# Expert outputs of the first layer scattered into eight zeroed regions instead of added into the residual rows

## What was changed

The expert outputs are no longer added into residual_rows. Each of the eight experts has a region of its own in device memory, 6000 rows of 128 values. In the attention stage ScalarE's DMA queue stores zeros over all the regions (64 stores of 384 KB, eight for each batch). In the expert stage the scatters write plainly into the region of their expert, and no expert waits for the one before. SyncE loads the residual rows (all batches) early in the stage. A piece is one batch of one region, 125 x 768 values; 52 pieces (six regions, and half of the seventh) are loaded in the expert stage, the even ones from SyncE's queue and the odd ones from ScalarE's, into a ring of 12 buffers, and VectorE adds each to resid, up to four after each group. The weights of experts 2 to 7 are loaded from ScalarE's queue instead of SyncE's. The other 12 pieces are loaded by SyncE into a ring of four, and VectorE adds them in the second layer, ahead of the statistics of their batch. The waits of the second layer for the residual loads are gone.

```diff
...
@@ -42,6 +42,10 @@
 ROW_W1 = HIDDEN + HIDDEN // 128
 F_TILES = HIDDEN // 128
 SLOT_TILES = CAPACITY // 128
+REGION_OF = (0, 1, 2, 3, 4, 5, 6, 7)
+REGIONS = max(REGION_OF) + 1
+LATE_RING = 4
+EARLY_BATCHES = 4
 SEARCH_BITS = 30
 SEARCHES = SEARCH_BITS // 2
 CHUNK_BITS, CAPACITY_BITS = CHUNKS.bit_length() - 1, CAPACITY.bit_length() - 1
@@ -72,13 +76,37 @@
     T.tile_table = ctx.enter_context(nc.sbuf_tensor("tile_table", [1, 2, MAX_TILES], I32))
     T.again = ctx.enter_context(nc.sbuf_tensor("rows_taken_again", [128, MAX_TILES], F32))
     T.blanks_stored = ctx.enter_context(nc.semaphore("blanks_stored"))
-    T.h3_loaded = [ctx.enter_context(nc.semaphore(f"h3_loaded_{n}")) for n in range(3)]
+    T.addend = [ctx.enter_context(nc.sbuf_tensor(f"addend_{n}", [TILE, TILES, D], F32)) for n in range(LATE_RING)]
+    T.addend_loaded = [ctx.enter_context(nc.semaphore(f"addend_loaded_{n}")) for n in range(LATE_RING)]
+    T.late_added = ctx.enter_context(nc.semaphore("late_added"))
     return T
-def load_residual(sp, T, rows, n, semaphore):
-    sp.dma_start(T.resid[:, n * TILES:(n + 1) * TILES, :],
-                 rows[n * SEQ:(n + 1) * SEQ, :].rearrange("(p i) d -> p i d", i=TILES)).then_inc(semaphore, 16)
+def in_batch(rows, n):
+
+    return rows[n * SEQ:(n + 1) * SEQ, :].rearrange("(p i) d -> p i d", i=TILES)
+
+
+def completed(region):
+
+    return max(e for e in range(EXPERTS) if REGION_OF[e] == region)
+
+
+def early_pieces():
+
+    return [(r, n) for r in range(REGIONS - 2) for n in range(BATCH)] + [(REGIONS - 2, n) for n in range(EARLY_BATCHES)]
+
+
+def late_pieces():
+
+    return [(r, n) for n in range(BATCH) for r in range(REGIONS - 2, REGIONS) if (r, n) not in early_pieces()]
+
+
+def load_late_piece(sp, T, regions, piece):
+    r, n = late_pieces()[piece]
+    if piece >= LATE_RING:
+        sp.wait_ge(T.late_added, piece - LATE_RING + 1)
+    sp.dma_start(T.addend[piece % LATE_RING][:], in_batch(regions[r], n)).then_inc(T.addend_loaded[piece % LATE_RING], 16)
 def late_weights(nc, ctx, T):
...
@@ -209,6 +237,7 @@
         mv3 = sb("mv3", [TILE, TILES, 2])
         ve3 = sb("ve3", [TILE, TILES])
         rs3 = sb("rs3", [TILE, TILES])
+        nothing = sb("nothing", [TILE, TILES * D])
         ps = ctx.enter_context(nc.psum_tensor("ps", [128, 8, 512], F32))
...
@@ -468,8 +498,16 @@
                     if t % 2:
                         step.then_inc(ready, 1)
+            def fill_regions(b, i):
+
+                for region in regions[2 * i:2 * i + 2]:
+                    act.dma_start(region[SEQ * b:SEQ * b + SEQ, :].rearrange("(p i) d -> p (i d)", i=TILES), nothing[:])\
+                        .then_inc(regions_filled, 16)
+
             def step(b, has_make, has_attend, has_close):
                 for i in range(TILES):
+                    if has_make and i < REGIONS // 2:
+                        fill_regions(b + 1, i)
                     if has_make and i == 5:
                         move_pair(make_done, MAKES * (b + 1) + 4, xnT, ps_make, 0, make_read)
                     if has_attend:
...
@@ -515,6 +554,7 @@
                 step(b, True, True, True)
             step(BATCH - 1, False, True, True)
             step(BATCH, False, False, True)
+            act.wait_ge(regions_filled, 16 * REGIONS * BATCH)
         @block.gpsimd
         def _(pool):
@@ -531,6 +571,7 @@
             pool.wait_ge(mask_made, 5)
             pool.affine_select(out=causal[:], in_=causal[:], compare_op=ALU.is_ge, fill=MASKED, base=0,
                                pattern=[[-1, TILE]], channel_multiplier=1).then_inc(mask_made, 1)
+            pool.memset(nothing[:], 0.0).then_inc(nothing_made, 1)
             def rsqrt(var_done, count, rs, ve, done, nm=None, shift=None):
...
@@ -901,6 +942,9 @@
     RING = 4
     LOOK_AHEAD = 3
     PER_EXPERT = GROUPS // EXPERTS
+    ADDENDS = 12
+    ADDS_PER_GROUP = 4
+    PIECES = early_pieces()
     with ExitStack() as ctx:
         def sb(name, shape, dt=F32):
             return ctx.enter_context(nc.sbuf_tensor(name, shape, dt))
@@ -922,6 +966,7 @@
         hT = sb("c_hT", [128, 2, F_TILES, GROUP * 128])
         ysum = sb("c_ysum", [128, GROUP, D])
         ys = sb("c_ys", [128, RING, GROUP, D])
+        addend = [sb(f"c_addend_{n}", [TILE, TILES, D]) for n in range(ADDENDS)]
         ps = ctx.enter_context(nc.psum_tensor("c_ps", [128, 8, 512], F32))
         ps_look = ps[:, 0:2, 0:HALF + 1]
@@ -937,24 +982,44 @@
         xT_done, xT_ready = sem("c_xT_done"), sem("c_xT_ready")
         h_done, h_ready = sem("c_h_done"), sem("c_h_ready")
         y_done, y_read, y_scaled = sem("c_y_done"), sem("c_y_read"), sem("c_y_scaled")
+        resid_loaded = sem("c_resid_loaded")
+        addend_loaded = [sem(f"c_addend_loaded_{n}") for n in range(ADDENDS)]
+        added = sem("c_added")
         block = ctx.enter_context(nc.Block())
         def wait(eng, semaphore, value):
             if not isinstance(value, int) or value > 0:
                 eng.wait_ge(semaphore, value)
+        def load_weights(eng, e):
+            parity = e % 2
+            wait(eng, y_read, PER_EXPERT * (e - 1))
+            eng.dma_start(b1_sb[parity][:], b1[e]).then_inc(w_loaded[parity], 16)
+            eng.dma_start(w1_sb[parity][:], w1[e]).then_inc(w_loaded[parity], 16)
+            eng.dma_start(w2_sb[parity][:], w2[e].rearrange("(f p) d -> p f d", p=128)).then_inc(w_loaded[parity], 16)
+            eng.dma_start(b2_sb[parity][:], b2[e].partition_broadcast(128)).then_inc(w_loaded[parity], 16)
+
+        def wait_landed(eng, e):
+            for G in range(PER_EXPERT * e, PER_EXPERT * (e + 1)):
+                eng.wait_ge(scattered[G % RING], 64 * (G // RING + 1))
+
+        def load_piece(eng, piece):
+            r, n = PIECES[piece]
+            wait_landed(eng, completed(r))
+            wait(eng, added, piece - ADDENDS + 1)
+            eng.dma_start(addend[piece % ADDENDS][:], in_batch(regions[r], n)).then_inc(addend_loaded[piece % ADDENDS], 16)
+
         @block.sync
         def _(sp):
-            for e in range(EXPERTS):
-                parity = e % 2
-                wait(sp, y_read, PER_EXPERT * (e - 1))
-                sp.dma_start(b1_sb[parity][:], b1[e]).then_inc(w_loaded[parity], 16)
-                sp.dma_start(w1_sb[parity][:], w1[e]).then_inc(w_loaded[parity], 16)
-                sp.dma_start(w2_sb[parity][:], w2[e].rearrange("(f p) d -> p f d", p=128)).then_inc(w_loaded[parity], 16)
-                sp.dma_start(b2_sb[parity][:], b2[e].partition_broadcast(128)).then_inc(w_loaded[parity], 16)
-            for r in range(RING):
-                sp.wait_ge(scattered[r], 64 * (GROUPS // RING))
-            load_residual(sp, T, h2_rows, 0, T.h3_loaded[0])
+            load_weights(sp, 0)
+            load_weights(sp, 1)
+            sp.wait_ge(y_read, 1)
+            for n in range(BATCH):
+                sp.dma_start(T.resid[:, n * TILES:(n + 1) * TILES, :], in_batch(h2_rows, n)).then_inc(resid_loaded, 16)
+            for piece in range(0, len(PIECES), 2):
+                load_piece(sp, piece)
+            wait_landed(sp, EXPERTS - 1)
+            load_late_piece(sp, T, regions, 0)
         @block.gpsimd
         def _(pool):
@@ -969,14 +1034,19 @@
             def scatter(G):
-                if G and G % PER_EXPERT == 0:
-                    for last in range(G - PER_EXPERT, G):
-                        pool.wait_ge(scattered[last % RING], 64 * (last // RING + 1))
+                e = G // PER_EXPERT
+                adds = REGION_OF[e] in REGION_OF[:e]
+                if adds and G % PER_EXPERT == 0:
+                    before = max(n for n in range(e) if REGION_OF[n] == REGION_OF[e])
+                    for first in range(PER_EXPERT * before, PER_EXPERT * (before + 1)):
+                        pool.wait_ge(scattered[first % RING], 64 * (first // RING + 1))
                 pool.wait_ge(y_scaled, G + 1)
                 for i in range(GROUP):
                     pool.indirect_dma_start(
-                        out=h2_rows[:, :], out_offset=bass.IndirectOffsetOnAxis(ap=ids_out[:, G % RING, i:i + 1], axis=0),
-                        in_=ys[:, G % RING, i, :], in_offset=None, compute_op=ALU.add).then_inc(scattered[G % RING], 16)
+                        out=regions[REGION_OF[e]][:, :],
+                        out_offset=bass.IndirectOffsetOnAxis(ap=ids_out[:, G % RING, i:i + 1], axis=0),
+                        in_=ys[:, G % RING, i, :], in_offset=None,
+                        compute_op=ALU.add if adds else ALU.bypass).then_inc(scattered[G % RING], 16)
             for G in range(RING):
                 gather(G)
@@ -1044,7 +1114,14 @@
                 act.copy(xsT[:], ps_x).then_inc(xT_ready, 1)
             move_x(0)
+            piece = 1
             for G in range(GROUPS):
+                for _ in range(2):
+                    if piece < len(PIECES) and G >= PER_EXPERT * (completed(PIECES[piece][0]) + 1) + LOOK_AHEAD:
```

(78 more changed lines are left out.)

## The computation

```python
h = conv(x) + bias                                  # 8 x 750 tokens, 128 features
h = h + causal_attention(layernorm(h))              # layer 0, with a layernorm of its own
# layer 0, experts that choose tokens:
x_flat = layernorm(h).reshape(6000, 128)
probs = softmax(x_flat @ Wr, axis=0)                # over the tokens
vals, idx = top_k(probs.T, 1024)                    # 8 experts, 1024 tokens each
out_e = gelu(x_flat[idx] @ W1 + b1) @ W2 + b2       # hidden size 512
output = zeros.at[idx.reshape(-1)].add((vals[..., None] * out_e).reshape(-1, 128))
h = h + output
h = h + sigmoid_attention(layernorm(h))             # layer 1, 8 heads
h = h + top1_experts(layernorm(h))                  # layer 1
```

## Where the time went without the edit

| | us |
|---|---|
| time, median of 3 runs | 1030.24 (1028.18 to 1031.73) |
| the profiled execution, its own time | 1027.46 |
| its span in the trace | 1025.6 |
| TensorE busy in the span | 800.0 (78%) |
| VectorE / ScalarE / GpSimd busy in the span | 536.7 / 532.6 / 446.4 |
| attention stage, 60 to 120 us: TensorE / VectorE / ScalarE busy | 53.87 / 40.93 / 29.41 |
| expert stage: TensorE on hidden products (L1015), output products (L1023), lookups (L999), transposes (L1006), 16 groups together | 66.2 + 66.9 + 22.6 + 12.9 = 168.6 |
| DMA in the expert stage, 390 to 420 us: share of the 16 engines, GB/s | 0.39, 61 |

### One profiled run, no edit

The page is one execution under the profiler, slowest core; times in us unless marked ns, Lnnn a source line. Parts: engine busy times, 40 slices in busy tenths (PEclk is TensorE's granted clock), DMA queues, the critical chain, the costliest instruction groups (busy, mean ns, idle before and its releaser), DMA issues. The chain is left out here.

```text
span 1025.6 us, 28453 instructions
## 1 busy us (share of the span) xinstructions
PE 800.0 (78%) x10491; PEld 599.0 (58%) x10492; DVE 536.7 (52%) x2145; ACT 532.6 (52%) x1002; POOL 446.4 (44%) x442
## 2 busy tenths in 40 slices
PE   3989988885103897777623799999999999299996
PEld 3777777763001565545412467677677675189995
DVE  1476666676487454343105236666566553455553
ACT  1454454553000332222202699999999999156663
POOL 2112122222101788888862223664673655434443
PEclk9999999998555899898966799999999999689998
DMA  2281111111302243443332563364354361133331
GB/s 57 55 224 47 47 47 32 47 32 42 34 2 57 44 89 66 66 66 66 43 31 91 149 154 101 94 136 118 87 137 116 87 144 36 37 91 89 89 92 33
DMA packets 73174, 78.93 MB, mean 77 GB/s; under 512 B 19611, under 2 KB 61467, under 8 KB 73059
## 3 DMA queue, kind: packets, MB, share of 16 engines
q1 hardware_dynamic: 53251, 58.03, 22.5%
q0 software_dynamic: 19136, 17.96, 9.5%
q10 hardware_dynamic: 672, 1.34, 0.6%
HBM read 46.89 MB, written 30.83 MB: 76 GB/s over the span
## 5 line engine op out<-in xcount | busy, mean ns | idle before, releaser
L1434 ACT ACTIVATE d_weights<-d_ps 125x750 f32<-125x750 f32 x384 | 284.6, 794 | 31.9 <-PE d_ps L1269 21.4
L1269 PE MATMUL d_ps<-d_qs,d_ks 96*32 96x375 bf16 (+1 forms) x3072 | 195.6, 327 | 12.9 <-DMA d_qs<-split_q 12.1
L1361 PE MATMUL d_ps<-d_weights,d_v_wide 125*32 125x188 f32 (+2 forms) x2944 | 190.3, 330 | 0.6 <-issue 0.4
L1361 PEld LDWEIGHTS d_ps<-d_weights,d_v_wide 125*32 125x32 f32 x2944 | 93.4, 110 | 32.2 <-issue 1.5
L977 POOL DMA_INDIRECT residual_rows<-c_ys,c_ids_out x64 | 101.5, 1586 | 23.7 <-issue 20.7
L538 POOL TENSOR_TENSOR rs<-ve,minus_half 125x6 f32<-125x6 f32 x24 | 31.9, 1328 | 182.1 <-DVE ve L584 182.1
L1269 PEld LDWEIGHTS d_ps<-d_qs,d_ks 96*32 96x32 bf16 (+1 forms) x3072 | 75.4, 96 | 58.7 <-issue 20.0
L1503 POOL DMA_INDIRECT moe_rows<-d_rows,d_place x48 | 59.0, 1229 | 112.0 <-DVE d_place L1668 82.3
L966 POOL DMA_INDIRECT c_xs<-x_rows,c_ids x64 | 63.9, 999 | 80.6 <-DVE c_ids L1074 64.7
L1052 ACT ACTIVATE c_hT<-c_ps,c_b 128x512 f32<-128x512 f32 x64 | 44.0, 687 | 93.4 <-PE c_ps L1015 93.0
L1916 POOL DMA_INDIRECT out<-e_out,e_token x54 | 52.4, 971 | 74.8 <-DVE e_out L2019 74.5
(11 more groups left out here) (276 smaller groups left out, 1552.6 us busy)
## 6 DMA issues: line engine op xcount, KB each, us to landing
e_rows<-moe_rows SPq DMA_DIRECT2D x54, 128.5 KB, 2.1
split_k<-d_parts SPq DMA_DIRECT2D x8, 562.5 KB, 4.4
d_ks<-split_k SPq DMA_DIRECT2D x16, 281.2 KB
d_qs<-split_q SPq DMA_DIRECT2D x15, 281.2 KB
c_w<-L_ffn_W SPq DMA_DIRECT2D x16, 256.0 KB, 3.2
split_q<-d_parts SPq DMA_DIRECT2D x7, 562.5 KB, 3.6
xpad<-x SPq DMA_DIRECT2D x16, 187.5 KB, 3.2
x_rows<-x SPq DMA_DIRECT2D x8, 375.0 KB
```

The costliest lines, as they stand in the source:

```text
L1269: mm = pe.matmul(out[c:end], lhsT[:, c:end], rhs, tile_position=(0, c), **flags)
L1361: mm = pe.matmul(ps_ao[half][32 * j:32 * j + 32, columns], v_wide[:, i, GROUP_HEADS * g + j, :], weights[:, s % WEIGHT_RING, j, columns], ...
L1434: act.activation(weights[:, s % WEIGHT_RING, 2 * u:2 * u + 2, :], ps_scores[u], ACT.Sigmoid, scale=HEAD_D ** -0.5)\
```

## Expected

GpSimd, at 12.7 us a group against 10.5 us of TensorE work, was taken to bound the expert stage and its tail. Gains of 1 + 10 less 4 us of costs gave 7 us less: 1023 us, range 1007 to 1038.

## Measured

New time over old: 1.1031, so slower.

The kernel after takes 1136.18 us, the median of 4 runs (1130.3 to 1139.54), against 1029.21 us before in the same comparison: a ratio of 1.1031 (95% interval 1.0978 to 1.1083), 10% slower. The forecast was 1023 us with a range of 1007 to 1038. Some runs of one kernel fall in a slower state; the ratios and intervals here leave them out, two of the ten runs with both reshapes further down.

A forecast was written before the change was run, and what follows sets the result against it.

The forecast's parts named there:

- the pricing of the added DMA: Attention stage: 64 zero-store issues on ScalarE, busy only half of that stage, were to cost 1 to 2 us.
- middle of the expert stage: First layer's expert groups: four additions, 3.8 us, before the search in eight groups; 170 us where there were 171.3.
- The strongest way to the other side: Loads slow gathers and hold additions, TensorE stalls 3 us more in eight groups, zeros cost 5 us: 1046 us; slower 0.20.
- the 120 GB/s of the loads: Expert stage, in the slower case: region loads of some 120 GB/s slow the gathers and hold VectorE's additions.
- The tail: End of the first layer's expert stage: closes 13 us after the last products instead of 23.3, minus 10 us.
- The second layer: Two additions before its first products, about 2 us, and ten more in its batches, about 1 us.
- the 7 us of the forecast: Whole kernel: net gain, 1 from the expert stage's middle plus 10 from its tail, less 4 of added costs.

The follow-up runs named there:

- both reshapes: The change with zero stores on 128 partitions and piece loads split into 112 and 13: 1031.9 us, median of 10 runs, ratio 1.0014 to before.

## Looking back

### Why the prediction was wrong

**Main cause.** The kernel takes 1136.18 us for 1029.21 because its new transfers between 125 partitions and memory, 24.6 MB of zero stores in the attention stage and 52 piece loads of 384 KB in the expert stage, get only about a third of the DMA engines: while the zeros run the busy share stays at 0.33 (5 of 16 would be 0.31) and the rate at about 126 GB/s. With the zero stores reshaped to 128 partitions and each load split into 112 and 13, same bytes, same queues, the kernel falls from 1136.18 to 1031.9 us. The zeros reshaped alone are worth 52 us of it (1084.21 us), the loads split alone 44 us (1092.09 us, one run).

**The step that failed** is the pricing of the added DMA. For the 64 zero stores the forecast took 1 to 2 us, because ScalarE was busy only half of the attention stage; they cost 54 us. Idle time of the issuer was the wrong quantity. With 128 partitions an issue takes 0.3 to 1.0 us; with 125 many take as little, but others hold ScalarE for up to 7.5 us. At 3.07 MB for each batch of about 25 us the zeros ask for 123 GB/s of the 126 that this shape gets, before the row stores of 125 partitions are counted, and over 150 to 158 us the two together took a share of 0.33. Issued from SyncE instead, the zeros cost as much (1129.58 us, one run): then TensorE waits 30.1 us for x.

**The pieces in time.** The forecast's middle of the expert stage held VectorE for four additions, 3.8 us, ahead of the search in eight groups, and took the loaded pieces as there: 170 us between the first and the last group's sum. It was 225.5 us, with 60.1 us of VectorE's waiting for pieces and 71 us of TensorE's waiting for the search behind them. The mechanism, search and lookup behind the additions, was right, and with the loads split and the zeros reshaped its size is nearly so: 177.7 us. Cutting the additions to one value in 128 brought that to 158.6 us, so the additions do cost 19 us.

**The clock.** Each stage that waits also shows a lower granted clock of TensorE, which the forecast did not count. From the start of the attention stage to the last logits copy it averages 0.97 of full speed before and 0.88 after, and the same products keep TensorE busy for 204 and 223 us; between the first and the last group's sum it is 0.93 and 0.84, with 133 and 140 us. So of the two losses of 54 us some 19 and 8 us are TensorE's own work at the lower clock. With the zeros alone reshaped the first figure is back at 0.96 while the second stays at 0.82; with the loads split too it is 0.92.

**The strongest way to the other side** in the forecast was this very chain, loads that hold the additions and zeros that slow the attention stage, but with 3 us for each of eight groups and 5 us for the zeros, 1046 us (added to the 1023 us these terms make some 1050). A slower kernel was given a chance of 0.20. The zeros were priced at a tenth of what they cost, and the 120 GB/s of the loads were never set against a capacity: 126 GB/s is all that this shape gets.

**The tail** was right in kind: the issue of a scatter without addition takes 1.14 us on average for 1.59, the last one starts 6.1 us after the last sum where it was 14.7, and the second layer starts 7.5 us sooner after the last sum (9.6 us with the reshapes) where 10 were forecast. **The second layer** was priced at 3 us more and took 1.7 more; with the reshapes it took 6.2 more, for a reason that stays open. So even with its DMA freed the change does not gain the 7 us of the forecast: 1031.9 us lies in the range of 1007 to 1038, but is not faster than before, since the middle took 6.4 us more where about 1 less was forecast.

**What the profile before could have said.** In its DMA view the row stores, also 125 partitions, never take the share above 3 tenths or 109 GB/s, while the loads of x, 64 partitions, reach 6 tenths and 200 GB/s. A share at which transfers of one shape stop while nothing else runs is a sign of how many engines they have.

### What to carry to other kernels

Before adding traffic, look at the DMA share while transfers of that shape run: if it stays at a fixed fraction, such as 0.33 for 125 partitions here, the rate at that fraction (126 GB/s) is the capacity to divide by. Choose the partition count of bulk transfers apart from the layout of the computation (zeros as 128 x 750 instead of 125 x 768, a load as 112 and 13 partitions): here it gave back 104 us of the 107 lost. And when a queue's issue takes microseconds, moving it to another queue moves the wait; look for the transfers that do not drain.

### What the runs showed that was not expected

Transfers of one shape can cap a stage at a third of the engines while the share looks low: in the profile's page of the kernel after, the DMA shares of the attention stage read 3 in most slices, which looks like slack and is saturation.

GpSimd's plain scatters take longer to issue beside VectorE's additions. With both reshapes and whole additions (953 ns each) the 64 scatters take 1185 ns on average, the last four 1.43 to 1.44 us; with the additions cut to 167 ns the same scatters take 991 ns, although the DMA share between the sums is higher then (0.74 for 0.66). What GpSimd and VectorE share there was not tested. The page "GPSIMD Engine Reference" of the Trainium skill names in the table of its section "Specifications" SBUF interfaces shared with VectorE, with contention when a VectorE instruction has two inputs in SBUF; the additions have two, and the two averages agree with it.
